# Attention block on one core: how far the row maxima run ahead of the exponentials

**Trace summary.** How to read it: one execution, slowest core, us unless ns; L and a number is a source line. 1 busy time by engine, 2 the same in 40 slices (tenths; PEclk the granted TensorE clock), 3 DMA queues, 4 the chain that set the end, 5 groups by cost and what they waited for, 6 DMA issues and landing times.

```text
span 448.8 us, 8813 instructions
## 1 busy us (share of the span) xinstructions
PE 406.9 (91%) x3268; PEld 136.6 (30%) x3268; DVE 353.4 (79%) x388; ACT 315.0 (70%) x617; POOL 208.4 (46%) x335
## 2 busy tenths in 40 slices
PE   4758699999999999999999999999999999999984
PEld 3323123222323232322323232323232233322323
DVE  4757687969698896969797998879796969999304
ACT  1220078859886796769886888768875988899980
POOL 8974544527345634727444634654462734100100
PEclk9955869999999998999999999999999999999996
DMA  5060024004521163103621172104520341112211
GB/s 173 12 140 1 17 68 114 28 0 122 136 72 33 38 172 100 53 24 110 128 74 28 54 180 76 53 28 130 127 75 3 111 123 54 50 51 58 77 47 41
DMA packets 37119, 33.43 MB, mean 74 GB/s; under 512 B 9876, under 2 KB 30612, under 8 KB 36948
## 3 DMA queue, kind: packets, MB, share of 16 engines
q1 hardware_dynamic: 36212, 32.08, 25.6%
q10 hardware_dynamic: 864, 0.79, 0.8%
HBM read 8.74 MB, written 10.48 MB: 43 GB/s over the span
## 4 chain that ended last, share of the span: by engine, by line
PE 48%; DVE 18%; issue 9%; SPq 7%; POOL 6%; DMA 6%; ACT 5%; POOLq 0%
PE ps_pv L519 17%; DVE neg_max L782 13%; PE ps_exp L509 10%; PE ps_max L497 6%; SPq L266 5%; DMA den<-pv_spill 5%; ACT probs L661 4%; PE ps_max L452 3%; PE ps_max L434 2%; PE ps_max L439 2%; PE ps_max L443 2%; PE ps_max L447 2%; DVE stats L730 1%; PE ps_exp L428 1%; PE ps_exp L467 1%
## 5 line engine op out<-in xcount | busy, mean ns | idle before, releaser
L782 DVE TENSOR_REDUCE neg_max<-ps_max 128x2 f32<-128x1024 f32 x256 | 297.3, 1217 | 16.6 <-PE ps_max L497 15.6
L661 ACT ACTIVATE probs<-ps_exp 128x512 f32<-128x512 f32 x512 | 272.0, 601 | 47.2 <-PE ps_exp L509 43.8
L509 PE MATMUL ps_exp<-q_stack,k_stack 64*128 64x512 bf16 x512 | 159.7, 388 | 6.9 <-ACT probs L661 5.5
L519 PE MATMUL ps_pv<-probs,vals 128*32 128x256 f32 (+1 forms) x1792 | 158.2, 426 | 0.1
L497 PE MATMUL ps_max<-k_stack,q_stack 64*128 64x512 bf16 x512 | 147.2, 396 | 11.3 <-DVE neg_max L782 9.5
L509 PEld LDWEIGHTS ps_exp<-q_stack,k_stack 64*128 64x128 bf16 x512 | 35.9, 94 | 120.4 <-ACT probs L661 86.3
L519 PEld LDWEIGHTS ps_pv<-probs,vals 128*32 128x32 f32 x1792 | 35.6, 108 | 83.7 <-issue 60.8
L887 POOL TENSOR_TENSOR max_cols<-neg_max,zeros 128x16 bf16<-128x16 f32 x32 | 7.0, 219 | 114.0 <-DVE neg_max L782 114.0
L497 PEld LDWEIGHTS ps_max<-k_stack,q_stack 64*128 64x128 bf16 x512 | 27.1, 94 | 29.3 <-DVE neg_max L782 23.5
L950 POOL TENSOR_TENSOR attnT<-num,rden 128x512 f32<-128x512 f32 x7 | 8.9, 1273 | 40.3 <-DMA rden<-rden_spill 40.3
L767 DVE RECIPROCAL rden_c<-den 128x64 f32<-128x64 f32 (+1 forms) x8 | 4.4, 551 | 27.6 <-DMA den<-pv_spill 27.6
(11 more groups left out here) (105 smaller groups left out, 342.5 us busy)
## 6 DMA issues: line engine op xcount, KB each, us to landing
pv_spill<-pv SPq DMA_DIRECT2D x31, 256.0 KB, 2.0
k_stack<-parts SPq DMA_DIRECT2D x48, 128.0 KB, 2.7
q_stack<-parts SPq DMA_DIRECT2D x42, 128.0 KB, 2.6
x_in<-x_dram SPq DMA_DIRECT2D x8, 256.0 KB, 3.7
out_dram<-y SPq DMA_DIRECT2D x8, 256.0 KB, 2.3
num<-pv_spill SPq DMA_DIRECT2D x7, 256.0 KB
rden<-rden_spill SPq DMA_DIRECT2D x7, 256.0 KB
q_stack<-max_rows SPq DMA_DIRECT2D x32, 32.0 KB, 1.9
```

The lines of the kernel that those rows point to most:

```text
L509: mm(act_bank("exp", t, g)[:, :], k_stack[b % 2][at, pair, kt * P:(kt + 1) * P], q_stack[b % 2][at, pair, :], start=True, stop=True).then_ ...
L519: last_mm = mm(ps_pv[VW * j:VW * (j + 1), columns], vals[b % 2][:, kt, HPU * u + j, :], probs[:, 2 * kt + j // 2, j % 2, columns], start=k ...
L661: activation(probs[:, t % STEPS, g, :], act_bank("exp", t, g)[:, :], ACT.Exp, scale=SCALE).then_inc(act_taken, 1)
L782: vec.tensor_reduce(neg_max[unit % 2][:, :, c // T, c % T], dve_banks("scores", m)[:, :, :], AX_X, ALU.max, negate=True).then_inc(dve_take ...
```

**Timings so far.**

| | before |
|---|---|
| median of 3 runs | 446.76 us (445.16 to 447.61) |
| profiled execution, its time / its span | 450.58 us / 448.8 us |
| TensorE matmul busy | 406.9 us, 91% |
| VectorE busy | 353.4 us, 79% |
| ScalarE busy | 315.0 us, 70% |
| GpSimd busy | 208.4 us, 46% |
| row maxima, one reduction (L782) | 1217 ns, 256 times |
| exponential, one tile (L661) | 601 ns, 512 times |
| maxima into the query stack (L287), issue to landing | 1.9 us median, 3.3 us longest |
| score matmuls (L509) waiting for that DMA, 60 to 430 us | 2.1 us in 4 waits |
| reciprocal (L767) waiting for the gathered sums, 60 to 430 us | 14.0 us in 6 waits |
| last transfer of maxima starts | 423.4 us |

**Computes.**

```python
xn = _layernorm(x)
ct_q = xn @ Wd_q_w + Wd_q_b
query = heads(ct_q @ Wu_q_w + Wu_q_b) + heads(_rope(ct_q @ Wq_r_w + Wq_r_b, cos, sin))
ct_kv = xn @ Wd_kv_w + Wd_kv_b
key = heads(ct_kv @ Wu_k_w + Wu_k_b) + heads(_rope(xn @ Wk_r_w + Wk_r_b, cos, sin))
value = heads(ct_kv @ Wu_v_w + Wu_v_b)
attn = softmax(einsum('bhqd,bhkd->bhqk', query, key) / scale)
attention = merge(einsum('bhqk,bhkd->bhqd', attn, value)) @ Wo_w + Wo_b
r = sigmoid(xr @ W_r.T)          # xr, xk: xn mixed with the xn of the token before
ffn = r * (square(relu(xk @ W_k.T)) @ W_v.T)
out = x + attention + ffn
```

**Patch.** The maxima run 13 steps ahead of the exponentials in place of 15. The last maxima of unit u are then made in step 8u-6 in place of 8u-8. Their split goes from step 8u-7 to 8u-5; the transpose, the copy and the DMA go from step 8u-4 to 8u-3. All other work keeps its step.

```diff
--- before.py
+++ after.py
@@ -23,7 +23,7 @@
 STEPS = 8
 SPB = UNITS * STEPS
 ALL = B * SPB
-LEAD = 15
+LEAD = 13
 FIRST = -18
 
 
@@ -89,7 +89,7 @@
         if t >= 0:
             for g in range(2):
                 act["exp", t, g] = len(act)
-        unit = unit_before(t, -4)
+        unit = unit_before(t, -3)
         if unit is not None:
             act["max", unit] = len(act)
         for job in ACT_JOBS:
@@ -950,7 +950,7 @@
                 gp.tensor_tensor(attnT[:, :], num[:, :], rden[:, :], ALU.mult).then_inc(attn_ready, 1)
 
             def step(t):
-                unit = unit_before(t, -7)
+                unit = unit_before(t, -5)
                 if unit is not None:
                     split_max(unit)
                 n = due("rstd", t)
```

**Effect.** Run time stayed within half a per cent, up by 0.44%.

| | before | after |
|---|---|---|
| median | 446.87 us (444.52 to 449.83, 22 runs) | 448.62 us (445.78 to 451.85, 22 runs) |
| ratio to before | | 1.0044 (95% interval 1.0023 to 1.0065) |
| profiled execution, its time / its span | 450.58 / 448.8 us | 448.84 / 447.0 us |
| score matmuls (L509) waiting for the maxima's DMA, whole span | 2.0 us in 4 waits | 12.0 us in 22 waits |
| reciprocal (L767) waiting for the gathered sums, 60 to 430 us | 14.0 us in 6 waits | 7.8 us in 6 waits |

The change costs 0.44%, 1.75 us by the medians. A ratio leaves out runs more than 1.5% above the fastest of their kernel, which touches only the two kernels with added matmuls (runs 8 and 9); the medians are of all runs. The two profiled executions can't be subtracted.

A forecast was written before the change was run, and what follows sets the result against it. It took TensorE, ScalarE and VectorE as nearly balanced from 56 us on. Filling 0, last maxima +0.2, late landing +2.5 and earlier gather -3.0 gave about -0.3 us: 446.4 us, range 442.8 to 450.0.

The forecast's parts named there:

- the one on the lead: Lead 13 for 15: two fewer leading reductions leave the filling at 0; the last two maxima add 0.2 us.
- The filling gets no shorter: Before the first exponential: reductions 6 and 7 fall behind the queries' and keys' copy; 0, give or take 0.8 us.
- the sum of my durations: From copy to first exponential: two reductions 2.4, split 1.2, transpose and copy with waits 1.0, landing 1.9 us.
- the copy: In the filling, the next batch's queries and keys: ends at about 50.2 us before, perhaps 0.5 us sooner after.
- The last two maxima: Near the kernel's end: the last two maxima come in two more steps, +0.2 us.
- The late landing of the maxima: Steady part: DMA one step later uses up 1.1 us slack; about 0.2 us wait in 14 of 31 units, +2.5 us.
- The gather of the sums comes earlier: SyncE's queue: sums start 0.75 us earlier; some 0.5 us of the reciprocal's wait reaches TensorE, six times, -3.0 us.
- These two terms together: Steady part: late landing of the maxima's DMA, +2.5 us, and earlier gather of the sums, -3.0 us.

The follow-up runs named there:

- runs 8 and 9: Seven extra bf16 matmuls in the filling: 8 in the changed kernel, 443.85 us, ratio 0.9957; 9 in the kernel before, 445.38 us, ratio 0.9974.

**Why the prediction was wrong.**

I forecast 446.4 us, no change that can be told. The kernel takes 448.62 us, ratio 1.0044 with an interval clear of 1. The time lay inside my range of 442.8 to 450.0 us, the direction was not seen.

**The main cause is the shorter lead itself, which I had put at 0.2 us and which costs some 2.4 to 2.7 us.** With the lead kept at 15 and only the hand-off (transpose, copy and DMA) one step later, the kernel measured 0.9984. With the lead of 13, its split and the same hand-off it measured 1.0044, and 1.0037 when run again (each against the kernel before beside it, on other chips). The step of my prediction that failed is the one on the lead: filling 0, last two maxima +0.2 us. Its sum took every duration as fixed and never asked what fewer matmuls do to TensorE's clock, nor what the moved split runs into. What the lead costs has two parts, which the runs separate only roughly.

**One part is TensorE's clock while the pipeline fills.** With the lead of 13, two pairs of score matmuls are gone from the stretch before the second batch's projections. In the profile after, TensorE stands idle there for 1.6 us in one piece, waiting for the layer norm. Its clock stays at half (1.2 GHz) until about 50 us, and the projection matmuls, fp32 with 512 columns, take twice as long (2.08 us a pair against 1.12). With the lead of 15 the clock was full from 40 us in three of five traces without added matmuls; with the lead of 13 in none of four. Seven added matmuls that only keep TensorE busy there brought the clock up at 36 us and took the changed kernel's median from 447.56 to 443.85 us, 3.7 us; a late clock, as told below, was left in 2 of its 12 runs, where the changed kernel beside it had 7 of 12. The same matmuls in the kernel before, 10 of whose 17 runs beside it had an early clock anyway, took off 0.7 us, and beside that no loss of the change can be told (0.9957 against 0.9974). That the clock costs this much is shown by these matmuls. That the two missing pairs make the late clock more frequent is inferred from the counts that follow.

**It is a matter of how often.** In the traces the first results of a unit go out at 70.0 to 70.9 us when the full clock comes early (34 to 40 us) and at 73.5 to 74.0 us when it comes late (48 to 50 us), with either lead (the kernel with the hand-off two steps ahead left aside). A run's mean granted clock tells the two apart: I drew the line at 0.958, between the traces, and near it the groups mix. The kernel before had a late clock in 17 of 72 runs, with a median of 448.0 us against 444.7 for the others. The changed kernel had it in 16 of 34. On one chip, in one series, it was 8 of 32 and 7 of 12. There the late clocks make about 0.9 us (a third more of the runs, times 2.7 us) of the 1.7 us between the means. The counts are small, so the share is an estimate. The Trainium skill ("TensorE: Matmul & The Clock Gate", Part 1: The HAM clock gate) says that the number of slow matmuls at the start is "run-variable" and that such a ramp is worth under 1% of a usual span. This case agrees with both: the 3.3 us between the two groups of the kernel before are 0.7% of 446, and they come and go between runs of one program.

**The other part isn't the clock.** In that same series the changed kernel was slower within each group as well, by the means: 445.56 against 444.80 us with an early clock, 448.26 against 447.38 with a late one. In the runs behind the 1.0044, its 13 runs with an early clock already had a median of 447.9 us, 1.0 us above the 446.87 of all runs of the kernel before, whose clocks in that series aren't on record. So the clock makes at most about half of the loss there.

**Point by point.**

- *The filling gets no shorter, 0 give or take 0.8 us.* At a like clock this held. The first exponential came 0.9 us later after the change, but the first results went out at 73.80 us against 73.93, and with the clock up early 69.95 against 70.32. From the end of the queries' and keys' copy to the first exponential it was 6.5 us, the sum of my durations. What was wrong is the copy: I expected its end near 49.7 us and it came at 50.7, because one projection more (2.08 us against 1.13) and a part of another ran at half clock. I took the profile of before as the kernel's usual filling, though its own time (450.58 us against a median near 447) said it wasn't: its clock was late too, and an early one is worth some 3 us.
- *The last two maxima cost 0.2 us.* Too small. From the last transfer of results but two to the last it took 18.6 us, where it had been 17.9 us, and 18.2 us with only the hand-off later: 0.4 to 0.7 us.
- *The late landing of the maxima costs 2.5 us.* (0.2 us in 14 units are 2.8 us, not 2.5.) The mechanism was right, the waits rose from 2.0 to 12.0 us, but most were hidden. The later hand-off with its place in the queue measured 0.9984 and the place alone 0.9952, so an estimated 1.4 us is paid. One step more (two steps ahead) and it is 25 us.
- *The gather of the sums comes earlier and gives 3.0 us.* Right in kind. The reciprocal waited 7.8 us in place of 14.0, and moving the maxima's DMA behind the input load and a pair of stack DMAs alone gave 2.1 us by the ratio (0.9952). Its interval, 1.1 to 3.2 us, holds my 3.0. These two terms together were -0.5 us in my sum and measured -0.7 us (0.9984).
- *Not in the sum at all:* the split on GpSimd now stands behind the layer norm once in each batch, and the transpose waited 3.7 us in 7 waits. Moving the layer norm one step earlier left 0.4 us of them and measured 1.002, not to be told from the change. Within the groups its medians were lower, 444.1 us against the changed kernel's 445.1 with an early clock and 447.5 against 448.1 with a late one, in 5 to 7 runs each: a hint that this conflict is much of the part that isn't the clock. With the hand-off kept four steps ahead the same conflict cost 3.8% (37.1 us of waits), so with the lead of 13 it could not stay where it was.

**What stays open.** A kernel with the filling of before, and the lead of 13 from step 3 on, took 1.0056, no better than the change. Its late clocks were 3 of 9, and its six runs with an early clock had a median of 447.1 us, 2.5 us above those of the kernel before. That fits a steady loss of 1 us or more. The traces are less clear: from the first unit's results going out to the last it was 352.3 us with the added matmuls at either lead, but 353.6 and 354.7 us for the changed kernel against 352.0 for the lead of 15 with the same hand-off. How the 1.75 us divide between the clock and the steady part is not settled. The counts of late clocks, too, come in part from different chips.

**What to carry to other kernels.**

Work taken out of a pipeline's filling may be what kept TensorE busy enough to have its full clock by the next heavy fp32 stage, so read the granted clock of the filling in more than one execution, and compare the profiled run's own time with the median before trusting it as the usual case. Follow a delay on to the first finished result before you call it a loss: here 0.9 us at the first exponential had gone by then. When one step of a software pipeline moves, check each queue for what now goes ahead of it and what now stands behind: here the DMA queue gave 1 to 3 us, and GpSimd's order may have taken some back. A hand-off has a cliff, so measure one step beyond.

**What the runs showed of the hardware that I had not expected.**

- Seven bf16 matmuls of 512 columns, 2.3 to 2.7 us of busy time, took 3.7 us off the median of a 447 us kernel; its trace has the full clock from 36 us and not from 50. In the kernel before they took off 0.7 us.
- Runs of one program fall into two groups by their mean granted clock: 448.0 us at 0.958 or less, 444.7 us above (72 runs of the kernel before). In the six traces with the full clock only from 48 us or later the mean clock was 0.948 to 0.955; in four where it was up by 40 us it was 0.963 or more, and in the fifth, of the much longer kernel with the hand-off two steps ahead, 0.957.
- The clock fell again in every trace: it was back at 0.50 for some 10 us around the first exponentials (from 50 to 55 us on), after a stretch in which TensorE made one pair of score matmuls in 1.13 us and waited for VectorE in between.
